# Attention and experts on eight cores: a head's rows of maxima read behind the second exp of a step, a normalisation and the last projections in another order

## The chip, the cores and the metric

The kernel runs on the 8 cores of one Trainium2 chip. Each core does its share alone: a quarter of the tokens of one of two sequences. The metric is the device time of the slowest core, in microseconds (us). PE is TensorE, DVE VectorE, ACT ScalarE, POOL GpSimd, SP the queue of SyncE, from which most DMAs are issued. In the rows of the trace "L714" is line 714 of the kernel. ACT's timeline shows the reading below as a CAST, since it turns f32 into bf16.

## The reference

```python
xn = _layernorm(x)                      # x: (2, 2048, 128)
# attention, 16 heads of 8 dimensions
q = _split_heads(query @ q_w.T + q_b, h) / scale
k = _split_heads(query @ k_w.T + k_b, h)
v = _split_heads(query @ v_w.T + v_b, h)
scores = jnp.einsum('bhqd,bhkd->bhqk', q, k)
attn = jax.nn.softmax(scores.astype(jnp.float32), axis=-1)
out = jnp.einsum('bhqk,bhkd->bhqd', attn, v)   # heads joined again
out = out @ out_w.T + out_b
# experts: 8 with low-rank parts, the two best by a softmax gate
x = x + attention(xn) + ffn(xn)
```

All of it is float32.

## The kernel before

**Work.** A core has 512 queries (TQ) and 2048 keys. q and k are cut into three bfloat16 parts each, so that a product of 48 rows gives scores of float32 precision. Each head's softmax needs the maximum of every query's scores. They are computed twice. `max_scores` (L837) writes scores with queries on partitions into psM, 128 x 1024 at a time, and DVE reduces them (`maxima`, L573), eight reductions a head, 128 in all. POOL's `cut` takes the row maxima together and cuts them into three bfloat16 parts. PE's `visit` (L853) turns them into 12 rows of psO, ACT's `read_rows` (L684) copies these to SBUF (m_rows), and POOL's `send_rows` (L449) carries them by DMA into the lowest rows of qM. With them the second product, `scores` (L893), gives the scores with the maximum already taken off, keys on partitions, and ACT's exp (L714) makes probs of it. `products` (L913) multiplies probs with v and sums into psO.

**Steps.** The main loop has 128 steps, 8 a head (h, s = divmod(t, 8)); a step has two halves of 512 keys by queries, so two scores, two exps and one products (four matmuls, eight records, of float32). The maxima run 16 units ahead, so they end with step 111. Every engine has its program written out by hand and they meet at semaphores. PE's step t: max_scores, scores 2t and 2t + 1, products of step t - 2, and where s is 3 the visit for head h + 1. Scores go into a ring of three banks (psE), five from step 114 on, and wait until the exp of three (five) before has left the bank. ACT's step: two exps; at s = 1 of even heads a `save` of psO (L705) between them; at s = 3 `read_rows(h + 1)`. Since the 12 rows lie in psO, the products behind step 3's wait for the reading (`s == VISIT - PV_LAG + 1`):

```python
if s == VISIT - PV_LAG + 1 and h + 1 < H:
    pe.wait_ge(m_rows_ready, h + 2)
```

`rows_at(h)` places them at partition 0 for odd h and at partition 32 for even h. In the prediction "an even head's reading" is the one in a step of an even head h, of rows at partition 0; "an odd head's" is of rows at partition 32. "Head 14's reading" is the last.

**Start.** x comes in four groups of 512 tokens. DVE makes `statistics(g)` (L500, L503), POOL the inverse deviation (rstd), DVE `normalise(g)` (L509), PE transposes (L743), ACT copies (L623), and PE, ACT and DVE then cut the projections into parts; DVE's `low_part` (L518) is the last, and SP stores the parts (L298) and loads them back (L311) before the first maxima. Ahead of the first transposes PE does 18 matmuls with the identity (L778) to be warm.

**End.** The first seven pairs of heads go by DMA into num and den, DVE makes ctxA of them, and `project_pairs` (L921) multiplies it with out_w into `out_bank`, one of four tiles of tokens at a time. `A_AT` says behind which step. DVE adds y (L605). The last pair's sums are copied by ACT (L724) and projected by L951 (even head, with the denominators) and L954 (odd head). For each of four tiles DVE takes the reciprocal (L609) and combines the even part (L612), ACT scales the odd part (L728), POOL adds both (L480). SP stores tiles 0 and 1, ACT tiles 2 and 3 (L730).

Of the kernel before, what the change touches and what calls it, by code (L numbers as in the profile page):

```python
# [23 lines left out]
ALU = mybir.AluOpType  # L24
# [47 lines left out]
WARM, WARM_AGAIN = 18, 3  # L72
Y_STEP = 1
TAIL = NSTEP - STEPS - LEAD + 2
A_AT = {NSTEP - 3: (0, 1), NSTEP - 2: (1, 2)}
PV_LAG = 2
NPB = 12
PG = 4
# [48 lines left out]
def program(nc, io):  # L127
    with ExitStack() as ctx:
# [86 lines left out]
        pads_set, projected, y_summed = sem("pads_set"), sem("projected"), sem("y_summed")  # L215
        last_saved, even_projected, odd_projected = (sem(n) for n in ("last_saved", "even_projected", "odd_projected"))
        r_ready, even_ready, odd_ready = (sem(n) for n in ("r_ready", "even_ready", "odd_ready"))
        out_ready, out_stored = sem("out_ready"), sem("out_stored")

        ORDER = [(0, 0), (1, 0), (0, 1), (1, 1), (2, 0), (3, 0), (2, 1), (3, 1)]  # L220

# [141 lines left out]
        def _(pool):  # L363
# [110 lines left out]
                if h % 2 and 3 <= h < H - 1:  # L474
                    sum_groups((h - 3) // 2)

            for j in range(GT):
                pool.wait_ge(even_ready, j + 1)
                pool.wait_ge(odd_ready, j + 1)
                pool.tensor_tensor(out_tok[:, j, :], even_part[:, j, :], odd_part[:, j, :], ALU.add).then_inc(out_ready, 1)  # L480

        @block.vector
        def _(dve):
# [12 lines left out]
            def statistics(g):  # L496
                js = range(g * GT, (g + 1) * GT)
                dve.wait_ge(x_in[g], 16)
                for j in js:
                    ins = dve.bn_stats(stats[:, j, :], x[:, j, :])  # L500
                then(ins)
                for j in js:
                    ins = dve.bn_aggr(mv[:, j, :], stats[:, j, :])  # L503
                ins.then_inc(var_ready, 1)

            def normalise(g, among=range(GT)):
                dve.wait_ge(rstd_ready, g + 1)
                for j in (g * GT + i for i in among):
                    dve.tensor_scalar(xn[:, j, :], x[:, j, :], mv[:, j, 0:1], rstd[:, j:j + 1], ALU.subtract,  # L509
                                      ALU.mult).then_inc(xn_ready, 1)  # L510
# [21 lines left out]
                then(dve.tensor_reduce(wmax[:], eq[:], AX.X, ALU.max))  # L532

            statistics(0)
            statistics(1)
            normalise(0)
            statistics(2)
            normalise(1)
            statistics(3)
# [60 lines left out]
                dve.tensor_scalar(ctxA[:, qs], ctxA[:, qs], vb, None, ALU.add).then_inc(ctxA_ready, 1)  # L600

            dve.wait_ge(y_done, 1)
            for i, js in enumerate((slice(0, GT - 1), slice(GT - 1, GT))):
                dve.wait_ge(projected, js.stop)
                dve.tensor_tensor(y_sum[:, js, :], out_bank[i][:, js, :], y_tok[:, js, :], ALU.add).then_inc(y_summed, 1)  # L605

            for j in range(GT):
                dve.wait_ge(even_projected, j + 1)
                dve.reciprocal(r_last[:, j, :], even_bank[j][:, D:D + 2]).then_inc(r_ready, 1)  # L609
                dve.wait_ge(r_ready, j + 1)  # L610
                dve.wait_ge(y_summed, 2 if j == GT - 1 else 1)
                dve.scalar_tensor_tensor(out=even_part[:, j, :], in0=even_bank[j][:, 0:D], scalar=r_last[:, j, 0:1],  # L612
                                         in1=y_sum[:, j, :], op0=ALU.mult, op1=ALU.add).then_inc(even_ready, 1)

        @block.scalar
        def _(act):
# [90 lines left out]
            for t in range(NSTEP):  # L707
                h, s = divmod(t, STEPS)
                for half in range(2):
                    n = 2 * t + half  # L710
                    act.wait_ge(scores_ready, n + 1)
                    if n >= NPB:
                        act.wait_ge(pv_done, (n - NPB) // 2 + 1)
                    act.activation(probs[:, n % NPB, :], ring(n), ACT.Exp).then_inc(exp_done, 1)  # L714
                    if half == 0 and s == PV_LAG - 1 and h and h % 2 == 0:
                        save(h // 2 - 1)
                    if half == 0 and s == VISIT and h + 1 < H:
                        read_rows(h + 1)
                if t == Y_STEP:
                    read_y()  # L720
            act.wait_ge(pv_done, NSTEP)
            act.wait_ge(sums_ready, NQ * (PAIRS - 2))
            for i in range(GT // NQ):
                act.copy(acc[(PAIRS - 1) % 2][:, i * P:(i + 1) * P], psO[:, i * P:(i + 1) * P]).then_inc(last_saved, 1)  # L724
            for j in range(GT):
                act.wait_ge(odd_projected, j + 1)
                act.wait_ge(r_ready, j + 1)
                act.activation(odd_part[:, j, :], odd_bank[j], ACT.Identity, scale=r_last[:, j, 1:2]).then_inc(odd_ready, 1)  # L728
            act.wait_ge(out_ready, GT)
            act.dma_start(io["out"][:, tiles[1], :], out_tok[:, tiles[1], :]).then_inc(out_stored, 16)  # L730

        @block.tensor
        def _(pe):
# [41 lines left out]
            def warm(dst, n):  # L775

                for _ in range(n):
                    pe.matmul(dst[:, 0:P], ident[:], ident[:], start=True, stop=True)  # L778
# [138 lines left out]
            def project_pairs(a, b):  # L917

                for j in range(a, b):
                    pe.wait_ge(ctxA_ready, 2 * j // GT + 1)  # L920
                    pe.matmul(out_bank[j // (GT - 1)][:, j, :], ctxA[:, j * P:(j + 1) * P], out_w, start=True, stop=True).then_inc(projected, 1)  # L921

            for t in range(NSTEP):
                h, s = divmod(t, STEPS)
# [12 lines left out]
                if t in A_AT:  # L937
                    project_pairs(*A_AT[t])
            products(NSTEP - 2)
            project_pairs(2, 3)  # L940
            products(NSTEP - 1)
            project_pairs(3, GT)
            warm(psM[:, 1, 1, :], 1)
            pe.wait_ge(loaded["w_end"], 16)
            for j in range(GT):
                if j % NQ == 0:
# [56 lines left out]
```

## Time and profile before

| what | us |
| --- | --- |
| median of three timed runs | 201.91 (201.41 to 202.75) |
| the profiled execution's own time | 200.87 |
| span of its slowest core (6) | 199.1 |
| spans of the eight cores | 197.4 to 199.1 |
| busy on PE, DVE, ACT, POOL in the span | 189.9, 172.9, 162.9, 88.0 |

The span goes from a core's first to its last instruction; the rest of the profiled execution's time lies around it. TensorE's granted clock was between 0.995 and 1.000 of full speed on every core. All times below are from core 6's span, counted from its first instruction. Busy PE includes matmuls that overlap, so a busy share near one doesn't say that PE is never held up.

### The profile page before, as it was taken

What the parts mean: (1) busy time and instruction counts of PE and PEld (TensorE: products, weight loads), DVE (VectorE), ACT (ScalarE), POOL (GpSimd) and SP (SyncE); (2) the same over time, 40 slices, a digit from 0 to 9 for tenths busy, and PEclk for the clock granted to TensorE, in tenths of its full rate; (3) what the DMA queues carried; (4) which work ended last, traced back from release to release, by engine and by line L of the source; (5) the groups of instructions that cost most, each with busy time, mean ns of one, the idle gap of its engine ahead of it and who ended that gap; (6) DMA issues with size and microseconds to landing.
All of it is one profiled execution on the core that took longest, in us unless ns stands there. A gap on an engine that the chain in (4) does not pass through costs nothing.

```text
span 199.1 us, 4873 instructions; the slowest of 8 cores (197.4 to 199.1 us)
## 1 busy us (share of the span) xinstructions
PE 189.9 (95%) x1760; PEld 75.7 (38%) x1761; DVE 172.9 (87%) x222; ACT 162.9 (82%) x325; POOL 88.0 (44%) x231
## 2 busy tenths in 40 slices
PE   6998989999999999999999999999999999999991
PEld 6864733355332333333333333332333333332361
DVE  4687689989899999999999999999999999955422
ACT  4177633347899999999999999999999999999962
POOL 1650294886625283438235532734283346322003
PEclk9999999999999999999999999999999999999998
DMA  5853459970050304224140000000000000000001
GB/s 118 172 194 64 117 145 300 280 178 29 1 122 25 95 12 126 78 47 104 34 119 5 13 5 2 1 18 3 3 10 9 2 1 16 1 0 18 2 3 53
DMA packets 12780, 12.56 MB, mean 63 GB/s; under 512 B 2484, under 2 KB 11668, under 8 KB 12756
## 3 DMA queue, kind: packets, MB, share of 16 engines
q1 hardware_dynamic: 11588, 12.01, 23.1%
q8 instruction: 14, 0.23, 0.5%
q0 software_dynamic: 1024, 0.11, 0.4%
q10 hardware_dynamic: 144, 0.13, 0.2%
q14 instruction: 10, 0.08, 0.2%
HBM read 7.29 MB, written 4.19 MB: 58 GB/s over the span
## 4 chain that ended last, share of the span: by engine, by line
PE 82%; SPq 3%; DVE 3%; DMA 3%; POOL 3%; ACT 2%; issue 2%; POOLq 0%; DVEq 0%; ACTq 0%
PE psO L913 35%; PE psM L837 19%; PE psE L893 15%; PE psO L778 3%; SPq L298 2%; DVE pmax L573 2%; PE psE L862 2%; PE psO L869 2%; ACT probs L714 1%; DMA kM<-k_slots 1%; DMA qM<-m_rows 1%; PE psM L761 1%; PE psM L921 1%; PE psE L743 1%; PE psM L893 1%
## 5 line engine op out<-in xcount | busy, mean ns | idle before, releaser
L573 DVE TENSOR_REDUCE pmax<-psM 128x1 f32<-128x1024 f32 x128 | 147.1, 1216 | 3.5 <-PE psM L837 3.0
L714 ACT ACTIVATE probs<-psE 128x512 f32<-128x512 f32 x244 | 130.2, 601 | 6.2 <-PE psE L893 3.3
L913 PE MATMUL psO<-probs,v_aug 128*30 128x256 f32 x1024 | 81.2, 390 | 0.7 <-ACT x L705 0.3
L893 PE MATMUL psE<-qM,kM 51*128 51x512 bf16 x244 | 51.2, 379 | 0.5 <-ACT probs L714 0.3
L837 PE MATMUL psM<-kM,qM 48*128 48x512 bf16 x256 | 49.2, 386 | 1.0 <-DMA kM<-k_slots 0.5
L449 POOL DMA_DIRECT2D qM<-m_rows x32 | 18.7, 585 | 45.5 <-ACT m_rows L684 45.5
L913 PEld LDWEIGHTS psO<-probs,v_aug 128*30 128x30 f32 x1024 | 20.2, 106 | 35.3 <-issue 26.9
L837 PEld LDWEIGHTS psM<-kM,qM 48*128 48x128 bf16 x256 | 12.3, 92 | 49.7 <-issue 41.2
L893 PEld LDWEIGHTS psE<-qM,kM 51*128 51x128 bf16 x244 | 21.6, 94 | 14.9 <-ACT probs L714 8.5
L411 POOL TENSOR_SCALAR rowmax<-pmax 128x1 f32<-128x1 f32 x64 | 17.4, 278 | 21.4 <-DVE pmax L573 20.4
L441 POOL TENSOR_TENSOR sums<-x 30x256 f32<-30x256 f32 x12 | 8.7, 726 | 0.9
L691 ACT ACTIVATE hs<-psE,w_ffn 128x512 f32<-128x512 f32 x6 | 4.1, 687 | 5.1 <-PE psE L862 5.1
L778 PE MATMUL psO<-ident 128*128 128x128 f32 x36 | 6.7, 373 | 1.6 <-POOL ident L368 1.6
L480 POOL TENSOR_TENSOR xn<-xn 128x128 f32<-128x128 f32 x4 | 1.8, 452 | 13.4 <-ACT xn L728 13.4
L778 PEld LDWEIGHTS psO<-ident 128*128 128x128 f32 x36 | 6.5, 285 | 1.6 <-POOL ident L368 1.6
L714 ACT ACTIVATE probs<-psM 128x512 f32<-128x512 f32 x12 | 7.0, 653 | 0.0
L426 POOL TENSOR_TENSOR hT<-hs 128x512 f32<-128x512 f32 x4 | 5.1, 1265 | 3.9 <-ACT hs L691 3.9
L391 POOL TENSOR_TENSOR am<-ga,mask 128x512 f32<-128x512 f32 x2 | 2.1, 1056 | 10.0 <-DVE mask L556 6.7
L623 ACT COPY xnT<-psE 128x512 f32<-128x512 f32 x4 | 2.3, 584 | 5.0 <-PE psE L743 5.0
L500 DVE BATCH_NORM_STATS2 stats<-x 128x6 f32<-128x128 f32 x16 | 3.5, 280 | 3.2 <-DMA x<-in_x 3.2
L862 PE MATMUL psE<-amT,w_ffn 128*128 128x512 f32 x12 | 6.3, 618 | 0.0
L605 DVE TENSOR_TENSOR xn<-psM,y_tok 128x384 f32<-128x384 f32 (+1 forms) x2 | 0.8, 425 | 6.0 <-PE psM L921 6.0
(126 smaller groups left out, 150.1 us busy)
## 6 DMA issues: line engine op xcount, KB each, us to landing
kM<-k_slots SPq DMA_DIRECT2D x32, 96.0 KB, 2.8
qM<-q_slots SPq DMA_DIRECT2D x16, 96.0 KB, 2.8
k_slots<-parts SPq DMA_DIRECT2D x4, 336.0 KB, 3.5
x<-in_x SPq DMA_DIRECT2D x4, 256.0 KB, 5.1
k_slots<-parts SPq DMA_DIRECT2D x4, 224.0 KB, 3.5
w_ffn<-in_w_ffn SPq DMA_DIRECT2D x1, 834.0 KB, 9.9
qM<-m_rows POOLq DMA_DIRECT2D x32, 3.0 KB, 1.7
k_slots<-parts SPq DMA_DIRECT2D x4, 112.0 KB, 4.3
```

Of the source, the lines that this page charges most:

```text
L411: pool.tensor_scalar(rowmax[:, i, qt:qt + 1], pmax[:, i, qt, 0:1], pmax[:, i, qt, 1:2], None, ALU.max).then_inc(rowmax_ready, 1)
L426: pool.tensor_tensor(hT[:, f, :], hs[f % 2][0][:], hs[f % 2][1][:], ALU.add).then_inc(h_ready, 1)
L441: pool.tensor_tensor(share(out[:], q), group(src, q), group(moved[q], q), ALU.add).then_inc(sums_ready, 1)
L449: pool.dma_start(qM[r:r + NPART, h, :].rearrange("n (t q) -> n t q", q=P), m_rows[h % 2][:]).then_inc(rows_loaded[h % 2], 16)
L573: dve.tensor_reduce(pmax[:, h % 2, qt, c:c + 1], psM[:, m % 2, :, :], AX.XY, ALU.max).then_inc(m_done, 1)
L691: act.activation(hs[f % 2][s][:], z_bank(f), ACT.Relu, bias=bi[:, f:f + 1]).then_inc(z_read, 1)
L714: act.activation(probs[:, n % NPB, :], ring(n), ACT.Exp).then_inc(exp_done, 1)
L778: pe.matmul(dst[:, 0:P], ident[:], ident[:], start=True, stop=True)
L837: mm = pe.matmul(psM[:, m % 2, half, :], qM[rows, h, qt * P:(qt + 1) * P], kM[rows, h, c * G:(c + 1) * G], start=True, stop=True)
L862: pe.matmul(z_bank(f), lora_b[:, f * P:(f + 1) * P], amT[s][:], start=False, stop=(s == 1), skip_group_check=True).then_inc(z_ready, 1)
L893: pe.matmul(ring(n), kM[rows, h, s * P:(s + 1) * P], qM[rows, h, :], start=True, stop=True).then_inc(scores_ready, 1)
L913: mm = pe.matmul(tiled(psO[32 * g:32 * g + VROWS, 0:HQ]), v_aug[:, key_tile(s, half), h // 2, w0:w0 + VROWS], share(probs[:, (2 * u + half ...
```

## The change

Three edits. ACT's `read_rows(h + 1)` at s = 3 moves from between the two exps to behind both. DVE's `normalise(0)` moves ahead of `statistics(1)`. And at the end projection 0 moves from behind step 125 to behind step 123, projections 2 and 3 both stand behind the last products, the warm matmul there goes, the two sums with y cover two tiles each, and the last tile's output is made by DVE alone from the odd bank, in place of ACT and POOL.

```diff
-A_AT = {NSTEP - 3: (0, 1), NSTEP - 2: (1, 2)}
+A_AT = {NSTEP - 5: (0, 1), NSTEP - 2: (1, 2)}
...
-            for j in range(GT):
+            for j in range(GT - 1):
                 pool.wait_ge(even_ready, j + 1)
                 pool.wait_ge(odd_ready, j + 1)
                 pool.tensor_tensor(out_tok[:, j, :], even_part[:, j, :], odd_part[:, j, :], ALU.add).then_inc(out_ready, 1)
...
             statistics(0)
+            normalise(0)
             statistics(1)
-            normalise(0)
             statistics(2)
...
-            for i, js in enumerate((slice(0, GT - 1), slice(GT - 1, GT))):
+            for i, js in enumerate(tiles):
                 dve.wait_ge(projected, js.stop)
...
-                dve.wait_ge(y_summed, 2 if j == GT - 1 else 1)
+                dve.wait_ge(y_summed, 2 * j // GT + 1)
...
+            dve.wait_ge(even_ready, GT)
+            dve.wait_ge(odd_projected, GT)
+            dve.scalar_tensor_tensor(out=out_tok[:, GT - 1, :], in0=odd_bank[GT - 1], scalar=r_last[:, GT - 1, 1:2],
+                                     in1=even_part[:, GT - 1, :], op0=ALU.mult, op1=ALU.add).then_inc(last_out, 1)
...
-                    if half == 0 and s == VISIT and h + 1 < H:
-                        read_rows(h + 1)
+                if s == VISIT and h + 1 < H:
+                    read_rows(h + 1)
...
-            for j in range(GT):
+            for j in range(GT - 1):
                 act.wait_ge(odd_projected, j + 1)
...
-            act.wait_ge(out_ready, GT)
+            act.wait_ge(out_ready, GT - 1)
+            act.wait_ge(last_out, 1)
...
-                    pe.matmul(out_bank[j // (GT - 1)][:, j, :], ctxA[:, j * P:(j + 1) * P], out_w, start=True, stop=True).then_inc(projected, 1)
+                    pe.matmul(out_bank[2 * j // GT][:, j, :], ctxA[:, j * P:(j + 1) * P], out_w, start=True, stop=True).then_inc(projected, 1)
...
-            project_pairs(2, 3)
             products(NSTEP - 1)
-            project_pairs(3, GT)
-            warm(psM[:, 1, 1, :], 1)
+            project_pairs(2, GT)
```

ACT in heads 1 to 3, before: exps are L714, the reading L684, the save of psO L705.

```order
L684 CAST m_rows<-psO 12x128
L714 ACTIVATE probs<-psE 128x512 x12
L705 COPY x<-psO 128x256
L714 ACTIVATE probs<-psE 128x512 x4
L684 CAST m_rows<-psO 12x128
L714 ACTIVATE probs<-psE 128x512 x16
```

The same stretch now (exps L718, reading L688, save L709).

```order
L688 CAST m_rows<-psO 12x128
L718 ACTIVATE probs<-psE 128x512 x11
L709 COPY x<-psO 128x256
L718 ACTIVATE probs<-psE 128x512 x5
L688 CAST m_rows<-psO 12x128
L718 ACTIVATE probs<-psE 128x512 x16
```

Each reading stands one exp later; the save stays where it was.

PE from the fourth step from the end to the first matmuls of the last pair, before: scores L893, products L913, projections L921, the warm matmul L778.

```order
L921 MATMUL psM<-w_ffn,rest 128x128
L893 MATMUL psE<-qM,kM 128x512
L893 MATMUL psM<-qM,kM 128x512
L913 MATMUL psO<-probs,v_aug 30x256 x4
L921 MATMUL psM<-w_ffn,rest 128x128
L893 MATMUL psM<-qM,kM 128x512
L893 MATMUL psE<-qM,kM 128x512
L913 MATMUL psO<-probs,v_aug 30x256 x8
L921 MATMUL psM<-w_ffn,rest 128x128
L913 MATMUL psO<-probs,v_aug 30x256 x4
L921 MATMUL psM<-w_ffn,rest 128x128
L778 MATMUL psM<-ident 128x128
```

And now (scores L898, products L918, projections L926), from behind step 126's scores on; L954 and L957 are the last pair's.

```order
L918 MATMUL psO<-probs,v_aug 30x256 x4
L926 MATMUL psM<-w_ffn,rest 128x128
L898 MATMUL psM<-qM,kM 128x512
L898 MATMUL psE<-qM,kM 128x512
L918 MATMUL psO<-probs,v_aug 30x256 x12
L926 MATMUL psM<-w_ffn,rest 128x128 x2
L954 MATMUL psE<-w_end,x 128x130
L957 MATMUL psE<-w_end,x 128x128
```

No projection stands between the last products any more, and two stand behind them.

DVE at the start, in the difference of before and now.

```order
 L500 BN_STATS stats<-x 128x6 x4
 L503 BN_AGGR mv<-stats 128x2 x4
+L509 TENSOR_SCALAR xn<-x,mv,rstd 128x128 x4
 L500 BN_STATS stats<-x 128x6 x4
 L503 BN_AGGR mv<-stats 128x2 x4
-L509 TENSOR_SCALAR xn<-x,mv,rstd 128x128 x4
```

The first normalisation stands ahead of the second statistics; the others keep their places.

## Rows read from the trace of the kernel before

**Rows 1.** The page: chain that ended last, by line, share of the span.

```profile
PE psO L913 35%; PE psM L837 19%; PE psE L893 15%; PE psO L778 3%; SPq L298 2%; DVE pmax L573 2%; PE psE L862 2%; PE psO L869 2%; ACT probs L714 1%; DMA kM<-k_slots 1%; DMA qM<-m_rows 1%; PE psM L761 1%; PE psM L921 1%; PE psE L743 1%; PE psM L893 1%
```

**Rows 2.** DVE's timeline, 64.2 to 68.55: start us, us, engine, line, operation.

```profile
64.08 4.61 DVE L573 TENSOR_REDUCE pmax<-psM 128x1 f32<-128x1024 f32 x4
```

**Rows 3.** ACT's timeline around head 2's reading, 68.95 to 69.75.

```profile
68.79 0.62 ACT L714 ACTIVATE probs<-psE 128x512 f32<-128x512 f32 x1
69.54 0.25 ACT L684 CAST m_rows<-psO 12x128 bf16<-12x128 f32 x1
69.70 0.58 ACT L714 ACTIVATE probs<-psE 128x512 f32<-128x512 f32 x1
```

**Rows 4.** PE's timeline behind head 2's visit, 69.35 to 71.75.

```profile
69.25 0.22 PE L853 MATMUL psO<-ident_bf,m_parts 128*12 128x128 bf16 x1
69.40 0.39 PE L837 MATMUL psM<-kM,qM 48*128 48x512 bf16 x2
...
69.94 0.64 PE L913 MATMUL psO<-probs,v_aug 128*30 128x256 f32 x8
70.51 0.39 PE L837 MATMUL psM<-kM,qM 48*128 48x512 bf16 x2
...
71.70 0.39 PE L837 MATMUL psM<-kM,qM 48*128 48x512 bf16 x2
```

**Rows 5.** ACT's timeline around head 3's reading, 77.9 to 79.25.

```profile
77.88 0.60 ACT L714 ACTIVATE probs<-psE 128x512 f32<-128x512 f32 x1
78.51 0.26 ACT L684 CAST m_rows<-psO 12x128 bf16<-12x128 f32 x1
78.80 0.60 ACT L714 ACTIVATE probs<-psE 128x512 f32<-128x512 f32 x1
```

**Rows 6.** PE's timeline behind head 3's visit, 78.35 to 80.9.

```profile
78.92 0.64 PE L913 MATMUL psO<-probs,v_aug 128*30 128x256 f32 x8
79.50 0.39 PE L837 MATMUL psM<-kM,qM 48*128 48x512 bf16 x2
...
80.82 0.39 PE L837 MATMUL psM<-kM,qM 48*128 48x512 bf16 x2
```

**Rows 7.** ACT's timeline around the last reading, 178.8 to 179.4.

```profile
178.73 0.63 ACT L714 ACTIVATE probs<-psE 128x512 f32<-128x512 f32 x1
179.20 0.24 ACT L684 CAST m_rows<-psO 12x128 bf16<-12x128 f32 x1
```

**Rows 8.** PE's timeline behind the last visit, 179.45 to 183.2.

```profile
179.59 0.64 PE L913 MATMUL psO<-probs,v_aug 128*30 128x256 f32 x8 [0.17 <-ACT m_rows L684]
...
182.25 0.64 PE L913 MATMUL psO<-probs,v_aug 128*30 128x256 f32 x8
183.10 0.39 PE L893 MATMUL psE<-qM,kM 51*128 51x512 bf16 x2 [0.21 <-DMA qM<-m_rows]
```

**Rows 9.** Line 449, POOL's transfers of rows: who waited (us, times); landing.

```profile
  PEld psE L893: 1.0, 2
...
DMA to landing us min/median/max: 1.6/1.7/3.7
```

**Rows 10.** PE's timeline at the start, 8.1 to 12.2.

```profile
8.15 1.03 PE L743 MATMUL psE<-ident,xn 128*128 128x128 f32 x4
...
11.74 0.60 PE L743 MATMUL psE<-ident,xn 128*128 128x128 f32 x4
```

**Rows 11.** DVE's timeline at the start, 13.5 to 15.

```profile
13.59 1.11 DVE L509 TENSOR_SCALAR xn<-x,mv,rstd 128x128 f32<-128x128 f32 x4 [0.40 <-POOL rstd L376]
14.92 0.75 DVE L518 TENSOR_SCALAR parts<-psM,w_qk 128x512 bf16<-128x512 f32 x1 [0.21 <-PE psM L789]
```

**Rows 12.** ACT's timeline at the end, 189 to 196.9.

```profile
191.08 0.59 ACT L714 ACTIVATE probs<-psE 128x512 f32<-128x512 f32 x1
...
196.16 0.37 ACTq L730 DMA_DIRECT2D out<-xn  x1
```

**Rows 13.** PE's timeline at the end, 190.9 to 193.3.

```profile
191.90 0.64 PE L913 MATMUL psO<-probs,v_aug 128*30 128x256 f32 x8
```

**Rows 14.** DVE's timeline at the end, 191 to 196.

```profile
192.08 0.56 DVE L605 TENSOR_TENSOR xn<-psM,y_tok 128x384 f32<-128x384 f32 x1 [5.61 <-PE psM L921]
193.00 0.29 DVE L605 TENSOR_TENSOR xn<-psM,y_tok 128x128 f32<-128x128 f32 x1 [0.36 <-PE psM L921]
...
195.11 0.35 DVE L612 SCALAR_TENSOR_TENSOR xn<-psE,r_last,xn 128x128 f32<-128x128 f32 x1
```

More of the change, by code:

```diff
@@ L217, in program @@
         r_ready, even_ready, odd_ready = (sem(n) for n in ("r_ready", "even_ready", "odd_ready"))
-        out_ready, out_stored = sem("out_ready"), sem("out_stored")
+        out_ready, last_out, out_stored = sem("out_ready"), sem("last_out"), sem("out_stored")
         ORDER = [(0, 0), (1, 0), (0, 1), (1, 1), (2, 0), (3, 0), (2, 1), (3, 1)]
```

## The prediction

> **What bounds the kernel now.** I read the chain that ended last first, then the timeline of single steps on PE, ACT and DVE. The chain [rows 1] runs almost wholly through PE: products L913, maxima matmuls L837, scores L893. That alone doesn't say whether PE is full or held up, so one step is laid beside its neighbour. From about 60 to 175 us a step is one max_scores, two scores and one products, and PE repeats it in 1.11 us where nothing interferes (max_scores at 69.40 and again at 70.51) [rows 4]. DVE's reductions come every 1.13 us when back to back: four in 4.61 us with one lasting 1.21, so (4.61 - 1.21) / 3 [rows 2]. ACT is free 0.47 behind the start of an exp (178.73 to 179.20) [rows 7]; I use 0.48, and 0.96 for two leaves it 0.15 to spare in a step. The three are so close that any delay of PE beyond 0.02 or so a step is real time. PE is delayed in a few steps of each head: after an even head's reading the step from 70.51 to 71.70 takes 1.19 (0.08 lost) [rows 4], after an odd head's the step from 79.50 to 80.82 takes 1.32 (0.21 to 0.22 lost) [rows 6]. In both the second score waits for a psE bank whose exp came late, because ACT stood behind the reading. DVE doesn't hide this: eight steps take 80.82 - 71.70 = 9.12 on PE [rows 4, 6] against 8 x 1.13 = 9.04 on DVE, so DVE is the one that waits.
>
> **The reading in even heads.** The reading is 0.25 on ACT. In head 2 the exp before it starts at 68.79, the reading only at 69.54 since it waits for the visit (69.25 + 0.22 = 69.47 [rows 4]), and the second exp at 69.70 [rows 3]. After the change that exp starts at 68.79 + 0.48 = 69.27, inside the old idle stretch, and the reading at 69.75; the next exp comes sooner than before, so the lost 0.08 goes. But the products of the step behind (69.94) may not write psO until the rows are read. The trace has this wait once, at the last head: reading 179.20, 0.24 long, products at 179.59 [rows 7, 8], so 0.15 from the reading's end to the matmul. The products therefore start at 69.75 + 0.25 + 0.15 = 70.15, not 69.94: 0.21 lost, 0.08 regained, net +0.13. Queued behind the waiting products are the next max_scores, for which DVE has no work in hand, and two scores. Six even heads (2 to 12) make +0.8.
>
> **The reading in odd heads.** Here the rows lie in psO from partition 32 on, in even heads from partition 0. In head 3 the reading starts at 78.51 and the next exp at 78.80 [rows 5]: 0.28 from start to start, where the even head's took 0.16 (69.54 to 69.70) [rows 3]. So behind the odd reading the exp begins only when the reading has ended, while behind the even one it overlaps it. Does the same happen in front, where an odd reading follows an exp that reads from partition 0? The trace can't tell: the exp of 77.88 ends at 78.48, the reading starts 0.03 later, and the visit had just ended too. Two bounds. Overlapped: second exp at 77.88 + 0.48 = 78.36, reading at 78.84, products at 78.84 + 0.26 + 0.15 = 79.25 against 78.92 [rows 6], so +0.33, less the 0.22 regained: +0.11. Not overlapped: reading at 78.36 + 0.60 + 0.03 = 78.99, products at 79.40, +0.48 - 0.22 = +0.26. I take the second, since it is nearest to what the other side of the same instruction shows. Seven odd heads (1 to 13): +1.8, at the lower bound +0.8. Head 0's reading waits for the visit either way and I count nothing.
>
> The Trainium skill, VectorE: DVE Perf Modes, "Two Vector instructions with no wait between them", says that a Vector instruction whose input from PSUM starts in another group of 32 partitions than the last one read from there is held until all earlier ones have finished. That is for VectorE; carried over to ScalarE it would hold the odd reading on both sides, and the sum would be the one with +0.26 a head, and without the hold the one with +0.11. By that rule the reading would be held on its far side too: the trace agrees, with 0.28 against 0.16.
>
> **The last reading (head 14).** ACT has no idle time there: exp 178.73, reading 179.20 [rows 7]. The reading goes to 179.68, 0.48 later, and so do the products of 179.59. From there PE runs without a pause to 182.25 [rows 8], so the products of 182.25 would end, and the next scores start, at 182.25 + 0.48 + 0.57 = 183.30. Head 15's scores started at 183.10, when the transfer of the rows had landed [rows 8]. The 0.57 is that of 69.94 to 70.51 [rows 4]. If the landing moves by the full 0.48 they start at 183.58, if it comes sooner (it was one of the slow ones) at 183.30: +0.20 to +0.48. From there to the last scores PE has seven steps and two projections, before as after, so the shift is carried to the end. I take +0.35.
>
> **Transfers of the rows.** POOL issues them right behind the reading, and its next cut and sum_groups are queued behind that; they come 0.2 to 0.5 later and nobody waits for them. Scores waited for the rows only twice [rows 9]: at head 15, and at head 8. There, behind an odd reading, the transfer moves 0.48 and PE 0.26, so the wait grows by up to 0.2 on this core: +0.15. Elsewhere a landing after a median of 1.7 [rows 9] lies inside the four steps, 4.4, up to the next head's first scores.
>
> **The start.** DVE normalises x's first group sooner, but PE's opening warm-up is in order ahead of the transposes and fills it until 8.15 [rows 10]. The four transposes there take 1.03, paced by DVE; the group at 11.74, whose inputs were long ready, takes 0.60. So 0.43 is the most that can come back. Group 1's statistics move behind the first normalisation; its transposes (11.74) stand behind two projections, and I count them as in time. What is late next is DVE: its last normalisation, which waits for POOL, ends at 13.59 + 1.11 = 14.70 [rows 11] whatever came first, and the low part of 14.92, behind which SP's nine stores and the load for the first maxima are queued, can't come before that. So -0.2, between 0 and -0.43.
>
> **The end.** Projections 2 and 3 now stand behind the last products. Those start 191.90 behind a projection [rows 13]; the last exp ends at 191.08 + 0.59 = 191.67 [rows 12], so they could start at 191.73: -0.17. The two projections then run while ACT copies psO, in the place of the warm matmul and the old last one. The sum with y becomes two adds of 256 columns, and the second, between the 0.29 of 128 columns at 193.00 and the 0.56 of 384 at 192.08 [rows 14], keeps DVE some 0.13 longer and so eats most of the 0.17 for the chain of the last tokens; I leave -0.1. After it DVE's last combination ends at 195.46 [rows 14]; before, ACT and POOL still worked until the store was issued at 196.16 [rows 12]. Now DVE does one more of 0.35 with two handovers of about 0.03 (as at 78.48 to 78.51 [rows 5]): 195.36 + 0.41 = 195.77, so -0.4 with the -0.1 in it, between -0.2 and -0.5. Of ACT's four and POOL's four instructions there one each goes. Projection 0, two steps earlier, waits for nothing but takes as much of PE as before: 0.
>
> **The sum** on the profiled execution (200.87, of which 199.1 is span): +0.8 + 1.8 + 0.35 + 0.15 - 0.2 - 0.4 = +2.5, 203.4. The profiled execution is 1.04 below the median of the three timed ones (201.91), so on that the forecast is **204.4**. A measurement of this kernel can tell about 1%, 2.0 us, from no change.
>
> **Rivals.** (a) The odd reading overlaps the exp ahead of it: 1.0 less, 203.4. The trace has no such start either way. 0.20. (b) The products don't meet the reading, for instance since ACT's step runs earlier throughout. Then both losses vanish for nothing: 6 x 0.08 + 7 x 0.22 = 2.0, plus 0.6 of start and end: 199.3. The recovered bank waits speak for it; against it, 69.75 + 0.40 = 70.15 is clearly behind 69.94, and the wait was seen at 179.59. 0.06. (c) PE's delay is absorbed, DVE or a queue between them setting the pace: only start, end and the last head count, -0.3, 201.6. Against it speak 9.12 and 9.04. 0.09. (d) Slower still: the rows' transfers, issued later, become the wait at several heads' starts. This decides once a transfer takes 4.4 or more less what the reading lost; the longest, 3.7 [rows 9], is near. Three more heads at 0.3 and a start that gives nothing: 204.4 + 0.9 + 0.2 = 205.5. 0.13. The forecast, with 0.5 either side, has 0.52.
>
> **Numbers.** The range 202.3 to 205.8 holds the forecast, (a) and most of (d), and leaves out (b) and (c). Slower by over 1% (above 203.9): 0.8 of the forecast, a fifth of (a), (d): 0.56. Faster by over 1% only in (b), with some room: 0.07. Within 1%: 0.37.
>
> **What would show it.** In an even head: reading 0.48 behind the second exp, products 0.15 behind the reading's end, the following step 1.11 and not 1.19, eight steps 0.13 longer. In an odd head: reading at the second exp's end, products 0.48 behind their place of before, eight steps 0.26 longer. The transposes of group 0 take 0.6 and the first maxima come 0.2 earlier. At the end the store is issued right behind DVE's last instruction and not 0.7 behind it. It is wrong if the products start in their old place behind the scores (then b), or if odd readings start 0.48 behind the exp (then a).

## The result, and the profile after

| | before | now |
| --- | --- | --- |
| median of six timed runs each, us | 201.66 (201.28 to 202.75) | 203.50 (203.19 to 203.74) |
| the profiled execution's own time | 200.87 | 203.44 |
| span of its slowest core | 199.1 (core 6) | 201.6 (core 7) |
| mean span of the eight cores | 198.71 | 201.01 |

The changed kernel takes 1.0092 of the time of before, with a 95% interval of 1.0072 to 1.0113: some 1.8 us slower, 1.5 to 2.3 by the interval. The forecast was 204.4, 2.5 above its baseline. All times below are those of core 7 where no other core is named; a "mean" is over the eight cores of one profiled execution. Ratios and their intervals leave out executions in the slower state, in which the cores of a die run some per cent longer at a lower granted clock; medians are over all runs.

The page's chain that ended last, and its costliest groups with the idle time ahead of them, answer to [rows 1]:

```profile
PE 62%; ACT 13%; issue 9%; DMA 5%; DVE 5%; SPq 3%; POOL 2%; ACTq 0%
PE psO L918 28%; PE psM L842 15%; PE psE L898 11%; ACT probs L718 10%; DMA x<-in_x 4%; DVE pmax L573 2%; PE psE L867 2%; SPq L298 2%; ACT m_rows L688 2%; PE psO L874 2%; DMA kM<-k_slots 1%; PE psE L748 1%; POOL hT L426 1%; PE psO L867 1%; POOL rowmax L411 1%
...
L573 DVE TENSOR_REDUCE pmax<-psM 128x1 f32<-128x1024 f32 x128 | 147.4, 1217 | 5.9 <-PE psM L842 5.1
...
L918 PE MATMUL psO<-probs,v_aug 128*30 128x256 f32 x1024 | 81.2, 390 | 5.0 <-ACT m_rows L688 3.4
```

ACT's exps (L718) stand in the chain with 10% where they had 1%, and the reading, L688, with 2% where it had none. The products wait 3.4 for the reading, eight times: in the seven odd heads and at the last reading. DVE's reductions wait 5.1 for PE, 13 times; the two answers below, first of before, then of now, are the waits of that one line:

```profile
L573 DVE TENSOR_REDUCE pmax<-psM x128: 1210/1214/1226, 25.7 to 174.2; 128x1 f32<-128x1024 f32 x128
its engine sat idle before it (us, times) until:
  PE psM L837: 3.0, 6
```

```profile
L573 DVE TENSOR_REDUCE pmax<-psM x128: 1214/1215/1226, 26.5 to 177.1; 128x1 f32<-128x1024 f32 x128
its engine sat idle before it (us, times) until:
  PE psM L842: 5.1, 13
```

PE was late for DVE six times and now is 13 times: a delay of PE is not swallowed by the engine that runs beside it. The two counts are the same on every core of either execution.

**An even head's step.** ACT around head 2's reading, and PE behind its visit, answer to [rows 3, 4]; columns are start us, us, engine, line, operation, and "x3" means three back to back.

```profile
69.20 1.60 ACT L718 ACTIVATE probs<-psE 128x512 f32<-128x512 f32 x3
70.67 0.24 ACT L688 CAST m_rows<-psO 12x128 bf16<-12x128 f32 x1
70.95 0.60 ACT L718 ACTIVATE probs<-psE 128x512 f32<-128x512 f32 x1
```

```profile
70.16 0.22 PE L858 MATMUL psO<-ident_bf,m_parts 128*12 128x128 bf16 x1
70.31 0.39 PE L842 MATMUL psM<-kM,qM 48*128 48x512 bf16 x2
...
71.05 0.64 PE L918 MATMUL psO<-probs,v_aug 128*30 128x256 f32 x8
71.62 0.39 PE L842 MATMUL psM<-kM,qM 48*128 48x512 bf16 x2
...
72.73 0.39 PE L842 MATMUL psM<-kM,qM 48*128 48x512 bf16 x2
```

The reading starts 0.13 before the last of the three exps ends (69.20 + 1.60 = 70.80), so it overlaps it; that exp alone started at 70.19. It ends at 70.91 and the products follow 0.14 later. (The exp of 70.95 waits for its score, so its distance from the reading tells nothing here.) The step with the reading takes 71.62 - 70.31 = 1.31, where one takes 1.11, and the next one is back to 1.11 (72.73 - 71.62), where it was 1.19 [rows 4].

**An odd head's step.** The same for head 3, which answers to [rows 5, 6].

```profile
78.29 1.70 ACT L718 ACTIVATE probs<-psE 128x512 f32<-128x512 f32 x3
80.02 0.26 ACT L688 CAST m_rows<-psO 12x128 bf16<-12x128 f32 x1
80.30 0.60 ACT L718 ACTIVATE probs<-psE 128x512 f32<-128x512 f32 x1
```

```profile
79.42 0.39 PE L842 MATMUL psM<-kM,qM 48*128 48x512 bf16 x2
...
80.42 0.64 PE L918 MATMUL psO<-probs,v_aug 128*30 128x256 f32 x8 [0.40 <-ACT m_rows L688]
80.99 0.39 PE L842 MATMUL psM<-kM,qM 48*128 48x512 bf16 x2
...
82.09 0.39 PE L842 MATMUL psM<-kM,qM 48*128 48x512 bf16 x2
```

Here the reading starts 0.03 after the last exp's end (78.29 + 1.70 = 79.99): held, not overlapped. The products wait 0.40 for it, the step takes 1.57, and the next one 1.10 where it was 1.32 [rows 6].

**By stages.** Each number is a mean over cores, from the starts of the first maxima, of the first scores of a step, of the last exp, and from the span's end.

| stretch | before | now | difference |
| --- | --- | --- | --- |
| span's start to the first maxima | 25.15 | 25.41 | +0.26 |
| the stretch from there to step 14 | 37.44 | 37.60 | +0.16 |
| steps 14 to 109 | 109.94 | 112.10 | +2.16 |
| steps 110 to 118 (last reading) | 9.09 | 9.57 | +0.48 |
| step 119, up to head 15's scores | 1.02 | 0.91 | -0.11 |
| steps 120 to 126 | 7.16 | 7.06 | -0.10 |
| last exp's start to the span's end | 7.98 | 7.44 | -0.54 |

From step 127 to the last exp it is 0.92 in both. The differences add up to the +2.3 of the mean spans. Eight steps of an even head took 9.197 (median) and take 9.319; of an odd head 9.118 and 9.363.

### The profile page after: what moved, and what is told of

The parts are those of the page before. It is cut to its first block, busy times and chain, and to the rows that moved or that the text cites. A ratio compares the mean times of both kernels' runs of the same rounds, so it can differ in the third digit from the quotient of the medians.

```text
span 201.6 us, 4869 instructions; the slowest of 8 cores (200.2 to 201.6 us)
## 1 busy us (share of the span) xinstructions
PE 187.8 (93%) x1759; PEld 74.0 (37%) x1759; DVE 173.6 (86%) x223; ACT 164.2 (81%) x324; POOL 87.5 (43%) x230
## 3 DMA queue, kind: packets, MB, share of 16 engines
q0 software_dynamic: 1024, 0.11, 0.4%
## 4 chain that ended last, share of the span: by engine, by line
PE 62%; ACT 13%; issue 9%; DMA 5%; DVE 5%; SPq 3%; POOL 2%; ACTq 0%
PE psO L918 28%; PE psM L842 15%; PE psE L898 11%; ACT probs L718 10%; DMA x<-in_x 4%; DVE pmax L573 2%; PE psE L867 2%; SPq L298 2%; ACT m_rows L688 2%; PE psO L874 2%; DMA kM<-k_slots 1%; PE psE L748 1%; POOL hT L426 1%; PE psO L867 1%; POOL rowmax L411 1%
## 5 line engine op out<-in xcount | busy, mean ns | idle before, releaser
L718 ACT ACTIVATE probs<-psE 128x512 f32<-128x512 f32 x244 | 132.0, 602 | 8.3 <-PE psE L898 6.4
L918 PE MATMUL psO<-probs,v_aug 128*30 128x256 f32 x1024 | 81.2, 390 | 5.0 <-ACT m_rows L688 3.4
L898 PE MATMUL psE<-qM,kM 51*128 51x512 bf16 x244 | 49.0, 378 | 0.3 <-ACT probs L718 0.3
L918 PEld LDWEIGHTS psO<-probs,v_aug 128*30 128x30 f32 x1024 | 20.6, 106 | 41.9 <-issue 23.5
L842 PEld LDWEIGHTS psM<-kM,qM 48*128 48x128 bf16 x256 | 12.2, 92 | 50.3 <-issue 38.1
L898 PEld LDWEIGHTS psE<-qM,kM 51*128 51x128 bf16 x244 | 20.6, 94 | 12.2 <-ACT probs L718 4.8
L783 PE MATMUL psO<-ident 128*128 128x128 f32 x36 | 6.0, 343 | 1.6 <-POOL ident L368 1.6
L718 ACT ACTIVATE probs<-psM 128x512 f32<-128x512 f32 x12 | 7.1, 671 | 0.2 <-PE psE L898 0.2
L480 POOL TENSOR_TENSOR xn<-xn 128x128 f32<-128x128 f32 x3 | 1.4, 451 | 13.1 <-ACT xn L732 13.0
L783 PEld LDWEIGHTS psO<-ident 128*128 128x128 f32 x36 | 5.8, 256 | 1.6 <-POOL ident L368 1.6
L605 DVE TENSOR_TENSOR xn<-psM,y_tok 128x256 f32<-128x256 f32 x2 | 0.8, 425 | 6.4 <-PE psM L926 6.4
L509 DVE TENSOR_SCALAR xn<-x,mv,rstd 128x128 f32<-128x128 f32 x16 | 4.4, 339 | 1.9 <-POOL rstd L376 1.9
```

The lines of the kernel that those rows point to most:

```text
L842: mm = pe.matmul(psM[:, m % 2, half, :], qM[rows, h, qt * P:(qt + 1) * P], kM[rows, h, c * G:(c + 1) * G], start=True, stop=True)
L898: pe.matmul(ring(n), kM[rows, h, s * P:(s + 1) * P], qM[rows, h, :], start=True, stop=True).then_inc(scores_ready, 1)
L918: mm = pe.matmul(tiled(psO[32 * g:32 * g + VROWS, 0:HQ]), v_aug[:, key_tile(s, half), h // 2, w0:w0 + VROWS], share(probs[:, (2 * u + half ...
```

## The experiments

Each kernel below was timed against the kernel before on the same chip. That one's median was 202.25 beside the first four, the seventh and the eighth kernel, 202.02 in a single run beside the fifth and sixth, and 202.28 beside the last two.

### The parts apart

The reading alone, in the kernel before:

```diff
-                    if half == 0 and s == VISIT and h + 1 < H:
-                        read_rows(h + 1)
+                if s == VISIT and h + 1 < H:
+                    read_rows(h + 1)
```

> The kernel before with the reading alone moved behind both exps. If the reading is the whole loss: six pairs of heads 0.37 longer each (18.69 in place of 18.32 from score to score), about 2.4 us more in all (ratio 1.011 to 1.013), more than the full change, since the end's gain is missing. If start and end edits lose too, this one alone gives less than the full change, 1.0 to 1.5 us.

The start alone (`normalise(0)` ahead of `statistics(1)`):

> The kernel before with normalise(0) alone moved. The prediction had 0.2 gained. The trace of the changed kernel has the first projection 0.7 earlier (mean of the cores) but DVE's first low part no earlier, since DVE's normalisations end later: then 0 to 0.3 us slower. If the first projection sets the start: 0.4 or more faster.

The end alone (`A_AT`, the last projections, two sums of 256 columns, the last tile by DVE):

> The kernel before with the edits of the end alone. From the last exp's start to the span's end 7.45 in place of 7.99: 0.5 us faster (ratio about 0.9975). If the end of the trace differs by chance of the last transfer: no difference.

Start and end together, which is the changed kernel with its reading put back between the exps:

> The changed kernel with the reading back between the exps. If the three parts add up: the sum of the last two, 0.2 to 0.5 us faster than before. If the reading and the start interact: otherwise.

| kernel | median | ratio, 95% interval | even head | odd head | last exp to the end |
| --- | --- | --- | --- | --- | --- |
| reading | 204.80 | 1.0136 (1.0096 to 1.0176) | 9.320 | 9.364 | 7.98 |
| start | 202.00 | 1.0001 (0.9976 to 1.0026) | | | |
| end | 201.58 | 0.9964 (0.9942 to 0.9986) | 9.197 | 9.118 | 7.54 |
| start and end | 201.34 | 0.9961 (0.9931 to 0.9991) | 9.197 | 9.118 | 7.48 |

The reading alone brings back both head times of the changed kernel to 0.001; without it both are those of before. So the whole loss is the reading's: +2.8 (1.9 to 3.6) by this timing. The end gives back 0.7 (0.3 to 1.2), where its stretch of the profile is 0.44 shorter. The start gives nothing that the interval, half a microsecond to either side, shows. The three ratios add up to 1.0101, inside the interval of the changed kernel.

### Does the hold follow the partition?

The odd reading's hold could come from where its rows lie (partition 32) or from something else in odd heads: an even head has a save of psO in its second step, the step behind has other work. The reading is late in this kernel too, and the two places are swapped, in `rows_at`:

```diff
-            g = (h - 1) % 2
+            g = h % 2
```

> The reading behind both exps as the only edit, and the rows of maxima of even and odd heads change places in psO: the even heads' readings now start at partition 32, the odd ones' at partition 0. If ACT holds a reading whose start partition differs from the exp's: in even heads reading 0.62 behind the second exp and eight steps about 0.28 longer than before, in odd heads 0.48 behind and about 0.1 longer; together still 0.37 a pair. If the hold belongs to odd heads for another reason (no save of psO there): no difference from the unswapped kernel, 0.13 and 0.24.

ACT around head 2's reading and then around head 3's (core 7):

```profile
68.04 1.10 ACT L714 ACTIVATE probs<-psE 128x512 f32<-128x512 f32 x2
69.17 0.26 ACT L684 CAST m_rows<-psO 12x128 bf16<-12x128 f32 x1
69.45 1.08 ACT L714 ACTIVATE probs<-psE 128x512 f32<-128x512 f32 x2
...
77.43 1.09 ACT L714 ACTIVATE probs<-psE 128x512 f32<-128x512 f32 x2
78.40 0.24 ACT L684 CAST m_rows<-psO 12x128 bf16<-12x128 f32 x1
78.57 1.09 ACT L714 ACTIVATE probs<-psE 128x512 f32<-128x512 f32 x2
```

The roles are exchanged. Head 2's reading now starts 0.03 after the exps' end (69.14) and the next exp 0.28 behind it; head 3's starts 0.12 before the end (78.52) and the next exp 0.17 behind it. An even head takes 9.497, 0.30 more than before, an odd one 9.207, 0.09 more. (The time was 206.36 in a single run, whose slowest core had a mean granted clock of 0.987; the head times don't depend on it.) The 0.30 is 0.05 more than the held reading cost in odd heads; why is open. The hold is the partition's, on both sides of the reading. The rule for VectorE that the prediction carried over to ScalarE (the Trainium skill, VectorE: DVE Perf Modes, "Two Vector instructions with no wait between them") describes this: the trace agrees, with 0.03 behind the exp's end from partition 32 and 0.12 to 0.13 ahead of it from partition 0. Only these two places were tried.

### One exp later still

If products behind the reading pass their delay straight to PE, another exp ahead of it must cost another 0.48 and more a head. The reading moves behind the first exp of the next step:

```diff
-                    if half == 0 and s == VISIT and h + 1 < H:
+                    if half == 0 and s == VISIT + 1 and h + 1 < H:
```

> The reading one exp later still, behind the first exp of the following step, as the only edit. If the products' wait for the reading is the loss, it grows with the delay: the reading moves by another 0.76 in even heads and 0.66 in odd ones, so 13 x 0.7 = 9 us more than with the reading behind both exps, about 11.5 over the kernel before (213). If the reading costs by its place on ACT and not by who waits for it, about the same as behind both exps, 204.

The waits of the products (core 5, the slowest), where before had 0.2, once:

```profile
L913 PE MATMUL psO<-probs,v_aug x1024: 376/379/403, 51.2 to 206.4; 128*30 128x256 f32 x171
its engine sat idle before it (us, times) until:
  ACT m_rows L684: 14.9, 15
```

The time was 215.25 in a single run, the spans 211.9 to 213.3, which was the expected 213 on spans. An even head takes 10.097, an odd one 10.027: 0.90 and 0.91 over before, and 0.78 and 0.66 over the reading moved by one exp, where 0.76 and 0.66 were expected. The products in PE's step 4 wait for every reading. So the cost has no ceiling near 0.25; it grows with each exp that stands ahead.

### Where did the start's gain go?

In the changed kernel the first group's transposes do come sooner, yet nothing arrives at the first maxima. DVE on core 6 of the changed kernel answers to [rows 11]:

```profile
6.17 1.11 DVE L509 TENSOR_SCALAR xn<-x,mv,rstd 128x128 f32<-128x128 f32 x4 [1.45 <-POOL rstd L376]
...
9.89 1.43 DVE L509 TENSOR_SCALAR xn<-x,mv,rstd 128x128 f32<-128x128 f32 x4 [0.24 <-POOL rstd L376]
11.24 0.86 DVE L500 BATCH_NORM_STATS2 stats<-x 128x6 f32<-128x128 f32 x4
...
13.92 1.11 DVE L509 TENSOR_SCALAR xn<-x,mv,rstd 128x128 f32<-128x128 f32 x4 [0.40 <-POOL rstd L376]
14.95 0.74 DVE L518 TENSOR_SCALAR parts<-psM,w_qk 128x512 bf16<-128x512 f32 x1
```

The second normalisation takes 1.43 here. On the five cores on which it starts just behind the first of POOL's memsets of constants (0.08 to 0.09) it takes 1.43 to 1.44; on the three on which it starts over 0.5 behind, 1.08 to 1.09; the first low part starts at 14.95, as before (14.92 [rows 11]), right behind the last normalisation. Two changes, one at a time, on top of "start and end". First POOL's ten memsets of rank_w and v_aug move behind its last inverse deviation:

> The edits of start and end without the reading's, and on POOL the memsets of rank_w and v_aug behind the last inverse deviation in place of between the second and the third. If the start's gain was lost to DVE's chain of normalisations, held by POOL (the third rstd comes late behind the memsets, and the second normalisation takes 1.43 in place of 1.08 beside them): the first low part comes 0.3 to 0.5 earlier and the time falls by 0.2 to 0.4 against the same kernel with the memsets in place (ratio about 0.9945). If the transfers on SP's queue or the landing of x set the start: no change, 0.996.

Then DVE's first low part also moves ahead of its last normalisation:

```diff
             normalise(2)
-            normalise(3)
             low_part(0, 0)
+            normalise(3)
```

> The same, and DVE's first low part ahead of the last normalisation. If that normalisation is what the low part stands behind: first low part and first store 0.3 earlier still, but group 3's transposes and the third low part later; the stores are back to back, so the first maxima gain only if the third group's low part isn't the later one: ratio 0.992 to 0.997.

The kernel with the memsets moved took 201.58, 0.9983 (0.9961 to 1.0005), so nothing was gained, and the mean first low part came at 15.39 (15.37 in "start and end"). But the theory isn't refuted by this, since the memsets didn't leave the chain. DVE on core 6 of this kernel:

```profile
10.14 1.08 DVE L509 TENSOR_SCALAR xn<-x,mv,rstd 128x128 f32<-128x128 f32 x4
...
13.83 1.43 DVE L509 TENSOR_SCALAR xn<-x,mv,rstd 128x128 f32<-128x128 f32 x4 [0.41 <-POOL rstd L376]
```

The second normalisation is back at 1.08 and the last one starts sooner, at a mean of 14.03 in place of 14.34. Now the last one is the one that starts with the memsets, and it takes 1.43 to 1.44 on all eight cores in place of 1.11. What one end of the chain gained the other lost. With the low part first, DVE on core 6 reads:

```profile
12.70 1.08 DVE L509 TENSOR_SCALAR xn<-x,mv,rstd 128x128 f32<-128x128 f32 x4
14.55 0.75 DVE L518 TENSOR_SCALAR parts<-psM,w_qk 128x512 bf16<-128x512 f32 x1 [0.77 <-PE psM L794]
15.22 1.11 DVE L509 TENSOR_SCALAR xn<-x,mv,rstd 128x128 f32<-128x128 f32 x4
```

The low part comes at 14.55 and now waits 0.77 for PE instead of standing behind a normalisation; on the mean of the cores it comes at 14.54, 0.83 sooner than in "start and end". So the last normalisation did hold it. The mean first maxima are at 25.20, the whole at 201.26, 0.9951 (0.9922 to 0.9980). Against "start and end" (0.9961) that is a hint of 0.2 us, not more.

The profiles alone can't settle what the start is worth, since one execution's first maxima differ from another's of the same start. Five executions with the old start (the kernel before, the reading alone, the end alone, and the two kernels with the swapped and the later reading) have a mean between 25.15 and 25.66, 25.47 together. Three with `normalise(0)` first (the changed kernel, the start alone, "start and end") have 25.41 to 25.64, 25.53 together. The low part first has 25.20, and 25.84 and 25.25 in the two kernels of the next section, which start in the same way. The kernel before is the lowest of its five, so the +0.26 in the table of stretches is mostly chance. What stays open is whether the order at the start is worth anything.

### What sets the end?

The last store was issued 0.31 earlier behind the last exp than before (4.77 and 5.08, means), but the span's end came 0.54 earlier. The store's landing is not it: in both kernels it landed 1.76 to 1.78 behind its issue and then 1.15 (before) or 0.89 (now) was left to the end. What is constant is the distance from the end of POOL's last addition (L480) to the span's end, 2.94 on every core of both (2.937 to 2.940). The trace has POOL's closing DRAIN there: it ends 2.71 behind that addition, and the span 0.23 behind the DRAIN. Theory: the end stands 2.94 behind POOL's last instruction. Rival: the store sets it, through SP's wait for both stores (`sp.wait_ge(out_stored, 16 * 2)`). Two kernels on top of the last one. In the first DVE makes the last two tiles' outputs and POOL and ACT make two, so that POOL ends sooner while the store goes out later:

```diff
-            for j in range(GT - 1):
+            for j in range(GT - 2):
                 pool.wait_ge(even_ready, j + 1)
...
-            dve.wait_ge(even_ready, GT)
-            dve.wait_ge(odd_projected, GT)
-            dve.scalar_tensor_tensor(out=out_tok[:, GT - 1, :], in0=odd_bank[GT - 1], scalar=r_last[:, GT - 1, 1:2],
-                                     in1=even_part[:, GT - 1, :], op0=ALU.mult, op1=ALU.add).then_inc(last_out, 1)
+            for j in (GT - 2, GT - 1):
+                dve.wait_ge(even_ready, j + 1)
+                dve.wait_ge(odd_projected, j + 1)
+                dve.scalar_tensor_tensor(out=out_tok[:, j, :], in0=odd_bank[j], scalar=r_last[:, j, 1:2],
+                                         in1=even_part[:, j, :], op0=ALU.mult, op1=ALU.add).then_inc(last_out, 1)
...
-            for j in range(GT - 1):
+            for j in range(GT - 2):
                 act.wait_ge(odd_projected, j + 1)
...
-            act.wait_ge(out_ready, GT - 1)
-            act.wait_ge(last_out, 1)
+            act.wait_ge(last_out, 2)
```

> The changed kernel with the reading back between the exps, POOL's five memsets behind its last inverse deviation, and the first low part ahead of the last normalisation; on top of it DVE makes the outputs of both last tiles of tokens, POOL and ACT only those of the first two, so POOL's last addition is one cadence (0.46) earlier and ACT's store 0.3 to 0.4 later. Theory, the span ends a fixed 2.9 behind POOL's last addition as long as the store has landed by then: the last exp to the span's end falls from 7.47 by 0.1 to 0.2, after which the store's landing sets the end, and the whole time is 201.1 where the kernel before has 202.25. Rival, the last store sets the end: the stretch grows by the 0.35 by which the store is later, to 7.8, and the time to 201.6.

In the second POOL gets one memset of an unused tile behind its last addition; the tile is 128 x 1024, twice what the expectation names:

```diff
                 pool.tensor_tensor(out_tok[:, j, :], even_part[:, j, :], odd_part[:, j, :], ALU.add).then_inc(out_ready, 1)
+            pool.memset(scratch[:], 0.0)
```

> The same kernel without the two tiles, and with one memset of 128 x 512 of a tile that nobody reads, behind POOL's last addition; no other engine waits for it. Theory, the end stands a fixed 2.9 behind POOL's last instruction: the last exp to the span's end grows from 7.47 by about the memset's own length (0.3 to 1.0) while the last store is issued and lands where it did. Rival, the last store sets the end and POOL has slack: no change, 7.4 to 7.5.

POOL and ACT at the end of core 0: two tiles by DVE (span 198.1), then the longer POOL (span 199.3).

```profile
194.20 0.91 POOL L480 TENSOR_TENSOR xn<-xn 128x128 f32<-128x128 f32 x2 [13.29 <-ACT xn L733]
...
195.92 0.37 ACTq L735 DMA_DIRECT2D out<-xn  x1
```

```profile
194.09 1.37 POOL L481 TENSOR_TENSOR xn<-xn 128x128 f32<-128x128 f32 x3 [13.27 <-ACT xn L734]
195.40 0.95 POOL L482 MEMSET scratch<- 128x1024 f32 x1
...
195.73 0.37 ACTq L737 DMA_DIRECT2D out<-xn  x1
```

| kernel (means) | last exp to the store's issue | issue to landing | landing to the end | POOL's last end to the end | last exp to the end |
| --- | --- | --- | --- | --- | --- |
| before | 5.08 | 1.76 | 1.15 | 2.94 | 7.98 |
| changed kernel | 4.77 | 1.78 | 0.89 | 2.94 | 7.44 |
| low part first | 4.80 | 1.76 | 0.91 | 2.94 | 7.47 |
| two tiles by DVE | 4.93 | 1.76 | 0.415 | 2.98 | 7.10 |
| POOL longer | 4.85 | 1.77 | 1.79 | 2.92 | 8.40 |

A memset of 0.95 that nobody waits for moved the end by 0.93, with the store within 0.05 of where it was: the theory holds. (This kernel ran once, in 202.01.) With two tiles by DVE the store goes out 0.13 later, not 0.35, and so the end comes 0.37 sooner, more than the 0.1 to 0.2 expected. There the distance from landing to the end is 0.414 to 0.416 on all cores, and the one from POOL varies (2.95 to 3.00): so here the store sets it, as far as a distance that is the same on all cores can show; no run moved the store alone. (One core of this execution had a mean granted clock of 0.992 and a span of 201.9; its distances are those of the others.) So the end is the later of POOL's last end + 2.94 and the landing + 0.415. This kernel took 201.04 (nine runs), 0.9926 (0.9896 to 0.9955), the best of all, some 1.5 us under the kernel before.

## Why the prediction was right or wrong

**The bound: right.** PE's delays passed through to the time: DVE waited for PE 13 times where it had waited six, and eight steps went from 9.197 to 9.319 in even heads and from 9.118 to 9.363 in odd ones.

**Even heads, +0.13: right.** +0.12 by the median of the heads. The exp went into the idle stretch, the reading stood 0.48 behind its start (70.67 - 70.19), the products 0.14 behind its end (foretold 0.15), and the following step fell from 1.19 to 1.11.

**Odd heads, +0.26: right, and for its reason.** +0.245. The hold ahead of the reading, which no row of before showed and which the prediction chose as the nearer of two bounds, is there (0.03 behind the exp's end) and follows the partition. The number 203.4 of rival (a) is nearer to the measured 203.5 than the forecast's 204.4 is, but its mechanism, an overlapped odd reading, did not happen: both kinds of head would then have cost about 0.12, and with the reading late the odd ones cost 0.245. The nearness comes from smaller terms elsewhere.

**Head 0: counted nought, gained a little.** The step behind its reading went from 1.19 to 1.11, and since the reading waited for the visit in both kernels nothing was lost ahead of it. It is most of why the stretches up to step 110 came to +2.32 and not to the 6 x 0.122 + 7 x 0.245 = 2.45 of the heads alone.

**The last reading, +0.35: right up to head 15's scores, then 0.10 came back.** +0.48 on steps 110 to 118 and -0.11 on step 119, so +0.37, between the bounds as foretold. But "the shift is carried to the end" failed: steps 120 to 126 took 7.16 and now take 7.06. In the kernel before, the five cores that waited least for head 15's rows lost 0.10 to 0.17 in steps 124 and 125; now no core does. The reading alone (7.07) and the end alone (7.06) each take this loss away. So steps 110 to 126 grew by 0.27 in all. On core 7 PE's trace, which answers to [rows 7, 8], shows how:

```profile
182.96 0.64 PE L918 MATMUL psO<-probs,v_aug 128*30 128x256 f32 x8 [0.65 <-ACT m_rows L688]
...
185.63 0.64 PE L918 MATMUL psO<-probs,v_aug 128*30 128x256 f32 x8
186.20 0.39 PE L898 MATMUL psE<-qM,kM 51*128 51x512 bf16 x2
```

The products waited 0.65 for the reading, where they had waited 0.17 [rows 8], and head 15's scores at 186.20 follow the products of 185.63 by 0.57, the distance without a wait: the transfer costs PE nothing any more.

**Transfers, +0.15: too much.** On core 7 scores waited for rows once, 0.4 and that of the weight load alone, at head 15 (before: twice, 1.0 [rows 9]). Head 8's growing wait was hung on a slow transfer that two of eight cores had in one execution. In the changed kernel only core 6 still has it, and there it fell from 0.34 to 0.17 instead of growing. Rival (d), which builds on the same waits, did not occur.

**The start, -0.2: no gain is seen.** The transposes took 0.60 on six of eight cores and the first projection came 0.73 sooner (9.15 against 9.88, means). But the same part of the prediction said that the low part could not come before DVE's last normalisation "whatever came first", and [rows 11] have those two back to back; a gain ahead of it couldn't pass. Besides, the new order put the second normalisation beside POOL's memsets, which the prediction didn't look at (+0.35 on five of eight cores). Taking -0.2 was a middle between -0.43 and 0 against its own argument. Alone it measured 1.0001, with an interval (0.9976 to 1.0026) that can't tell -0.2 from nought.

**The end, -0.4: the gain was -0.54, by another mechanism.** The step that failed is the end at the store: from "ACT and POOL still worked until the store was issued" the gain was counted as the store's 196.16 less 195.77, as if the span ended a fixed time behind it. The store's issue moved by 0.31, and 0.12 of that is the last products' earlier start, where the prediction had 0.17. What sets the end is POOL: with one addition fewer its last instruction ends sooner, and that stood 2.94 ahead of the end. The store is issued right behind DVE's last instruction, as foretold: on core 7 that is 198.52 + 0.35 = 198.87, and the store 198.96.

```profile
198.52 0.35 DVE L616 SCALAR_TENSOR_TENSOR xn<-psE,r_last,xn 128x128 f32<-128x128 f32 x1
```

**The sum.** +2.5 was forecast. By stages, with the start taken as nought, it is +2.3 - 0.26 = +2.0, and the timed runs say +1.8. The differences from +2.5 are the start (+0.2), the end (-0.14), the transfers (-0.15), the heads with head 0 (-0.3) and the last steps (-0.1). The missing gain of the start and the transfers that cost nothing cancel each other nearly, which is luck. The baseline was 201.91 in three runs and 201.66 in six, which accounts for 0.25 of the 0.9 between 204.4 and 203.5. The sum's 0.5 and this 0.25 leave 0.15, which is within the interval. The time is 0.92% above before, so it fell into the case within 1%, which had 0.37; the interval reaches over into slower by more than 1%, which had 0.56 because the sum was 0.7 too high.

## What to carry to other kernels

Where an engine that reads a shared buffer stands ahead of a producer that wants it back, place the reading by what the producer waits for, not by the reader's own idle time: one exp of 0.48 ahead of it cost 0.12 to 0.25 per head, two cost 0.90. Don't take half of an upper bound when the next instruction in line is already known not to move. Before moving work at the very end, measure the distance from each engine's last instruction to the span's end over all cores; the one that is constant sets it, and it can be an engine whose result nobody is waiting for.

## What the runs showed of the hardware

- ScalarE holds an instruction whose PSUM input starts at partition 32 when the one ahead read from partition 0, and the reverse: start to start the reading stood 0.62 behind the exp and the next exp 0.28 behind the reading, against 0.48 and 0.17 with all at partition 0. With the places swapped the hold moved along (9.497 and 9.207 for eight steps of even and odd heads).
- The span ended 2.94 behind the end of GpSimd's last instruction (2.92 where that was a memset) in each of the kernels where the store landed more than 0.42 ahead of the span's end; its closing DRAIN takes 2.71 of that. Where GpSimd ended sooner, 0.415 was left from the store's landing to the end. A memset of 0.95 at GpSimd's end cost 0.93.
- VectorE's four normalisations of 128 x 128 took 1.43 to 1.44 where they started 0.08 to 0.09 behind the first of GpSimd's memsets and 1.08 to 1.12 where they started over 0.5 behind it or apart from them: the second one on five of eight cores of the changed kernel, and, with the memsets moved, the last one on all eight.
